# Two attention and feed-forward layers in one launch: the last four units of the first feed-forward worked off by batch

## The edit

F0's units 0 to 11 stay as they are. Units 12 to 15 are worked off as eight items of 256 tokens each: 12 to 15 for batch 0, then 12 to 15 for batch 1, so that F0 has 20 items in place of 16 units. Batch 0's part of `Y_BANK` is whole after item 15; batch 1's last four items add into a bank of their own (5), and VectorE adds the two parts. Batch 0's copy, turn, residual, row statistics and inverse root stand in the order of work before item 19's silu, product and low half. Batch 1's stand in pass c, behind batch 0's first projections. Five of the low halves of F1's weights move on GpSimd from behind the last five units to behind items 3, 5, 7, 9 and 11. Four matmuls that only kept TensorE busy between F0 and pass c are gone. The load of ScalarE's Exp table moves behind batch 0's `c_inputs`. On VectorE, batch 0's half of pass c's setup moves behind `rows_in`, batch 1's half and the output norm's rows behind the last `c_reciprocals` ahead of slot 0, and `c_low(1)` behind the first two `c_masked`.

```diff
...
+OUT_IN_HALVES = {"f0": 4, "f1": 0}
...
-        self.gated = [u for u in range(self.units) if self.pattern[u] is not None]
+        cut = self.units - OUT_IN_HALVES[name]
+        self.items = [(u, slice(0, TOK)) for u in range(cut)]
+        self.items += [(u, slice(b * NT, (b + 1) * NT)) for b in range(NB) for u in range(cut, self.units)
+                       if OUT_IN_HALVES[name]]
+        self.parts = len(self.items)
+        self.gated = [i for i, (u, _) in enumerate(self.items) if self.pattern[u] is not None]
...
-        def b_bank(u):
+        def b_bank(L, u):
+            if L is L0 and u >= L.parts - 2:
+                return bank[B_BANKS[u - L0.parts + 2]]
             return bank[B_BANKS[u] if u < 3 else X_BANK if u == 3 else B_BANKS[(u - 1) % 3]]
-        Y_TURNED = (X_BANK, 5)
-        C_BANKS = (A_BANKS[(L0.units + 1) % 2], B_BANKS[(L0.units - 1) % 3])
+        Y_TURNED, LAST_Y = {L0.name: (6, 5), L1.name: (X_BANK, 5)}, 5
+        C_BANKS = (A_BANKS[(L0.parts + 1) % 2], B_BANKS[0])
...
-        START_BANK = dict(zip(START, (5, 2, 6, 4, 6, 1, 4, 6, 0, 5)))
+        START_BANK = dict(zip(START, (7, 2, 6, 4, 6, 1, 4, 6, 0, 5)))
...
-        N_BANKS, L_BANKS = (7, 3), (1, 3)
...
                 w0_lo_part(u)
             for n in range(len(WA_PIECES)):
                 wa_lo_part(n)
-            for u in range(L0.units):
+            def root_of_rows(b, own_count):
+                pool.wait_ge(r_given, 3 + b)
+                inverse_root(rs[:, 1, 2 * b:2 * b + 2], mv[:, 2 * b:2 * b + 2, 1], 2, own_count, 1.0 + LN_EPS,
+                             LN_EPS * LN_EPS).then_inc(r_made, 1)
+            for u in range(L0.parts):
+                if u == L0.parts - 1:
+                    root_of_rows(0, 8)
                 h_low(L0, u)
-                if u >= L0.units - W1_IN_L0:
-                    w1_lo_part(u - L0.units + W1_IN_L0)
+                if u % 2 and u // 2 in range(1, 1 + W1_IN_L0):
+                    w1_lo_part(u // 2 - 1)
             rest = list(range(W1_IN_L0 + W1_IN_START, L1.units))
...
+            inverse_root(rqb[:, 1, 0:H1], ss[:, 0, :], H1, 9, least=1e-24).then_inc(pool_own, 1)
             pool.wait_ge(c_ctx_read, 2)
-            pool.wait_ge(pool_own, 9)
+            pool.wait_ge(pool_own, 10)
             keys = kc32[:, :].rearrange("p (h c) -> p h c", h=H1)
             pool.tensor_tensor(keys, keys, rqb[:, 1, 0:H1].unsqueeze(2).to_broadcast([P, H1, C1]), ALU.mult)\
                 .then_inc(c_kcn, 1)
+            root_of_rows(1, 11)
...
-                        pe.wait_ge(S.h, u - 3 if u < 7 else u - 2)
+                    if i >= 4:
+                        late = L is L0 and i >= L.parts - 2
+                        pe.wait_ge(S.h, i - 3 if i < 7 else i - 1 if late else i - 2)
...
-                def down(u):
+                def down(i):
+                    u, part = L.items[i]
                     w, at = L.width[u], L.at(u) + 2 * L.width[u]
-                    pe.wait_ge(S.hi, u + 1)
-                    if u == 0:
+                    apart = L is L0 and part.start > 0
+                    first, to = L.parts - OUT_IN_HALVES[L.name] if apart else 0, bank[LAST_Y if apart else Y_BANK]
+                    pe.wait_ge(S.hi, i + 1)
+                    if i == 0:
                         pe.wait_ge(S.silu, 3)
+                    if apart and i == first:
+                        pe.wait_ge(S.gated, L.gated_through(L.first_unit[-1] - 1))
                     for q, (wt, ht) in enumerate(((w_hi, h_hi), (w_lo, h_hi), (w_hi, h_lo))):
                         if q == 2:
-                            pe.wait_ge(S.lo, u + 1)
-                        mm = pe.matmul(bank[Y_BANK][:, :], wt[0:w, at:at + P], ht[0:w, u % HS_BUFS, :],
-                                       start=(u == 0 and q == 0), stop=(u == L.units - 1 and q == 2))
+                            pe.wait_ge(S.lo, i + 1)
+                        mm = pe.matmul(to[:, part], wt[0:w, at:at + P], ht[0:w, i % HS_BUFS, part],
+                                       start=(i == first and q == 0), stop=(i == L.parts - 1 and q == 2),
+                                       skip_group_check=True)
                     mm.then_inc(S.down, 1)
+                def y_turn(b, count):
+                    pe.wait_ge(S.y_read, count)
+                    for t in range(2):
+                        a = b * NT + t * P
+                        mm = pe.transpose(bank[Y_TURNED[L.name][b]][:, t * P:(t + 1) * P], acc[:, a:a + P], eye[:, :])
+                    mm.then_inc(S.y_turned, 1)
...
-                for u in range(L.units):
+                for u in range(L.parts):
                     if L is L0 or u >= EARLY_UPS:
                         up(u)
+                    if L is L0 and u == L.parts - 1:
+                        y_turn(0, 1)
...
+                for v in range(L.parts):
+                    if L.down_slot(v) >= L.parts:
+                        if L is L0 and v >= L.parts - 2:
+                            c_context(v - L.parts + 2)
                         down(v)
-                for b in range(NB):
-                    pe.wait_ge(S.y_read, b + 1)
-                    for t in range(2):
-                        a = b * NT + t * P
-                        mm = pe.transpose(bank[Y_TURNED[b]][:, t * P:(t + 1) * P], acc[:, a:a + P], eye[:, :])
-                    mm.then_inc(S.y_turned, 1)
+                if L is L1:
+                    for b in range(NB):
+                        y_turn(b, b + 1)
+                return y_turn
...
-                    free = {("p", "k", 0): (S_OF[L0.name].x, NB), ("p", "v", 0): (c_tq, 1)}
+                    free = {("tk", 0, 2): (S_OF[L0.name].x, NB), ("p", "v", 0): (c_tq, 1)}
                     if w in free:
                         pe.wait_ge(*free[w])
...
                             mm = pe.transpose(bank[to][:, t * P:(t + 1) * P], xn[:, 2 * b + t, :], eye[:, :])
                         mm.then_inc(done, 1)
-            def pass_c():
+            def pass_c(y_turn):
+                S = S_OF[L0.name]
+                pe.wait_ge(S.gated, len(L0.gated))
+                pe.wait_ge(S.y_read, 2)
                 turn_rows(0)
                 keep_clock_up(1, parts=2, to=2)
                 pe.wait_ge(c_hi, 1)
                 for _, _, t in START[:2]:
                     pe.matmul(bank_of(("p", "k", t))[:, :], kv_lo[:, t * P:(t + 1) * P], wa_hi[:, INNER:2 * INNER],
                               start=False, stop=True).then_inc(c_proj, 1)
-                turn_rows(1)
-                for w in START[2:]:
+                for w in START[2:4]:
+                    c_work(w)
+                y_turn(1, 3)
+                for w in START[4:]:
                     c_work(w)
                 c_scores(0, 0)
                 c_scores(0, 1)
+                turn_rows(1)
                 for w in RAMP:
                     c_work(w)
...
             pe.wait_ge(rw_ready, 1)
             pe.wait_ge(c_clo, 1)
-            ffn(L0, w0_hi, w0_lo, lambda u: pe.wait_ge(w0_lo_made, u + 1))
-            keep_clock_up(4, to=1)
-            pass_c()
+            y_turn = ffn(L0, w0_hi, w0_lo, lambda u: pe.wait_ge(w0_lo_made, u + 1))
+            pass_c(y_turn)
             ffn(L1, w1_hi, w1_lo, lambda u: pe.wait_ge(w1_lo_made, u + 1))
...
+                        act.wait_ge(S.down, i - HS_BUFS + 1)
+                    act.copy(h_hi[0:w, i % HS_BUFS, part], h32[0:w, i % H_BUFS, part]).then_inc(S.hi, 1)
+                def y_in(b):
+                    part = slice(b * NT, (b + 1) * NT)
+                    act.wait_ge(S.down, L.parts - OUT_IN_HALVES[L.name])
+                    act.copy(acc[:, part], bank[Y_BANK][:, part]).then_inc(S.y_read, 1)
...
-                for u in range(L.units):
+                for u in range(L.parts):
+                    if L is L0 and u == L.parts - 1:
+                        y_in(0)
                     silu(u)
...
-                    for v in range(L.units):
+                    for v in range(L.parts):
                         if L.high_slot(v) == u:
                             h_high(v)
+                    if L is L0 and u == L.parts - 1:
+                        y_in(1)
...
                     act.wait_ge(c_kvc, 1)
                     act.activation(sq[:, 1, :], bank[C_BANKS[0]][:, :], ACT.Square).then_inc(c_ctx_read, 1)
                     act.copy(kc32[:, :], bank[C_BANKS[0]][:, :]).then_inc(c_ctx_read, 1)
-                    act.activation(warm[:, :], tg[:, 0:1], ACT.Exp)
-                act.wait_ge(S.down, L.units)
-                for b in range(NB):
-                    part = slice(b * NT, (b + 1) * NT)
-                    act.copy(acc[:, part], bank[Y_BANK][:, part]).then_inc(S.y_read, 1)
+                if L is L1:
+                    for b in range(NB):
+                        y_in(b)
...
             def pass_c():
                 c_context_in()
                 c_inputs(0)
+                act.activation(warm[:, :], tg[:, 0:1], ACT.Exp)
```

(124 more changed lines are left out.)

18 lines of the change are left out of this document (5 added, 13 removed).

## What the kernel has to compute

```python
x = x + jnp.tanh(g_xattn[0]) * _L0_xattn_ref(_layernorm(x), ctx_1024, mask0, ...)     # pass a
x = x + jnp.tanh(g_ffn[0]) * _L0_ffn_ref(_layernorm(x), router_w, router_b, w1, w3, w2)  # F0
x = x + jnp.tanh(g_xattn[1]) * _L1_xattn_ref(ctx_1024, _layernorm(x), mask1, ...)     # pass c
x = x + jnp.tanh(g_ffn[1]) * _L1_ffn_ref(_layernorm(x), Wg, routing_bias, W1, W2, W3, Ws1, Ws2, Ws3)  # F1
...
# F0: 4 experts of 512 hidden each, top 2 of 4 by a softmax router
h = jax.nn.silu(jnp.einsum('td,edf->etf', xf, w1)) * jnp.einsum('td,edf->etf', xf, w3)
expert_out = jnp.einsum('etf,efd->etd', h, w2)
out = jnp.einsum('te,etd->td', gates, expert_out)
...
# pass c: 8 heads of 64; keys are 256 token rows and 64 context rows, q and k of unit length
x = layer_norm(x, ln_x_w, ln_x_b); latents = layer_norm(latents, ln_l_w, ln_l_b)
q = l2norm(latents @ Wq) * q_scale
k, v = split(concatenate([x, latents]) @ Wkv); k = l2norm(k) * k_scale
out = layer_norm(softmax(q @ k.T * 8 + mask) @ v @ Wo, ln_o_w, ln_o_b)
```

## The kernel as it stood

| what | value |
|---|---|
| measured, median of 3 runs (lowest to highest) | 211.2 us (210.99 to 212.57) |
| the profiled execution: its time, and the span of its slowest core | 212.1 us, 210.3 us |
| spans of the eight cores | 207.9 to 210.3 us |
| mean granted TensorE clock, eight cores | 0.974 to 0.997 |
| busy share PE, DVE, ACT, POOL | 87%, 63%, 61%, 62% |
| 40.0 to 58.0 us (F0, middle): busy PE, DVE, ACT, POOL; clock | 17.26, 12.29, 16.31, 14.32 us; 1.00 |
| 61.0 to 71.5 us (F0, end) | 9.64, 6.74, 6.99, 10.36 us; 1.00 |
| 71.5 to 77.4 us (into pass c) | 5.44, 5.03, 1.87, 5.40 us; 1.00 |
| 77.4 to 88.0 us (pass c, batch 0's first work) | 8.35, 7.63, 7.56, 5.05 us; 0.84 |
| low half of h, 128x512, POOL | 1.30 us each |
| low half of a unit of F1's weights, POOL | 1.01 to 1.04 us each |
| 128x512 on ACT (silu, rounding), on DVE (product, gate) | 0.60 and 0.61, 0.69 and 0.69 us |
| pass c's setup on DVE, for one batch: memset, mask row; the output norm's two rows, once | 0.27 us, 0.77 to 0.84 us; 0.47 us |

### Its profile

The page is one execution under the profiler, slowest core; times in us unless marked ns, Lnnn a source line. Parts: engine busy times, 40 slices in busy tenths (PEclk is TensorE's granted clock), DMA queues, the critical chain, the costliest instruction groups (busy, mean ns, idle before and its releaser), DMA issues.

```text
span 210.3 us, 3062 instructions; the slowest of 8 cores (207.9 to 210.3 us)
## 1 busy us (share of the span) xinstructions
PE 182.1 (87%) x943; PEld 131.1 (62%) x943; DVE 132.0 (63%) x352; ACT 127.9 (61%) x280; POOL 130.6 (62%) x148
## 2 busy tenths in 40 slices
PE   0488889989999796999988898799789999999982
PEld 0356738768888455745664575567556888888851
DVE  1538536687657777686775767565678566566541
ACT  3049627999784827688995778841366354544531
POOL 0459963869669975359847399952024946556461
PEclk9999999999999998799999999999999999999998
DMA  5899999900000000000000000000000000000001
GB/s 110 189 264 299 332 311 325 319 16 0 3 2 0 0 0 3 2 0 2 0 3 0 0 0 0 5 0 3 0 0 0 0 2 3 0 0 0 0 6 50
DMA packets 4995, 11.83 MB, mean 56 GB/s; under 512 B 497, under 2 KB 2290, under 8 KB 4850
## 3 DMA queue, kind: packets, MB, share of 16 engines
q1 hardware_dynamic: 4258, 10.07, 15.9%
q0 software_dynamic: 144, 1.18, 1.7%
q10 hardware_dynamic: 576, 0.38, 0.9%
HBM read 11.36 MB, written 0.26 MB: 55 GB/s over the span
## 4 chain that ended last, share of the span: by engine, by line
PE 47%; DVE 16%; ACT 16%; POOL 9%; issue 8%; DMA 2%; POOLq 1%; ACTq 0%; DVEq 0%
PE bank L742 16%; PE bank L753 9%; ACT sc L1194 5%; POOL h_lo L509 4%; DVE sc L1579 4%; PE bank L935 2%; DMA ctxr<-in_ctx 2%; PE bank L611 2%; ACT sq L1156 2%; PE bank L818 2%; ACT act_t L1095 2%; DVE small L1583 2%; PE bank L874 2%; POOL rs L497 2%; ACT h_hi L1104 1%
## 5 line engine op out<-in xcount | busy, mean ns | idle before, releaser
L509 POOL TENSOR_TENSOR h_lo<-h,h_hi 128x512 fp32r<-128x512 f32 (+1 forms) x40 | 51.3, 1294 | 32.7 <-ACT h_hi L1104 31.9
L486 POOL TENSOR_TENSOR w_lo<-w_raw,w_hi 128x384 fp32r<-128x384 f32 (+1 forms) x40 | 39.8, 1014 | 10.4 <-DVE g L1458 3.7
L1472 DVE TENSOR_TENSOR h<-act_t,bank 128x512 f32<-128x512 f32 (+1 forms) x38 | 26.0, 687 | 23.6 <-ACT act_t L1095 23.5
L1095 ACT ACTIVATE act_t<-bank 128x512 f32<-128x512 f32 (+1 forms) x40 | 23.7, 598 | 25.4 <-PE bank L742 25.3
L517 POOL TENSOR_TENSOR sc<-sc,small 128x320 f32<-128x320 f32 x32 | 22.8, 736 | 14.7 <-DVE small L1590 14.2
L742 PE MATMUL bank<-xs_hi,w_hi 128*128 128x512 f32 (+1 forms) x74 | 29.5, 398 | 1.6 <-ACT act_t L1095 1.4
L742 PE MATMUL bank<-xs_hi,w_lo 128*128 128x512 f32 (+1 forms) x74 | 29.1, 393 | 0.0
L742 PE MATMUL bank<-xs_lo,w_hi 128*128 128x512 f32 (+1 forms) x74 | 29.0, 395 | 0.0
L1483 DVE TENSOR_TENSOR h<-h,bank 128x512 f32<-128x512 f32 (+1 forms) x38 | 25.6, 686 | 3.5 <-DVE h L1472 0.5
L1104 ACT CAST h_hi<-h 128x512 fp32r<-128x512 f32 (+1 forms) x40 | 24.2, 614 | 4.6 <-DVE h L1472 2.2
L1194 ACT ACTIVATE sc<-sc,small,rqb 128x320 f32<-128x320 f32 x32 | 20.7, 649 | 6.1 <-DVE small L1583 6.1
(11 more groups left out here) (225 smaller groups left out, 332.1 us busy)
## 6 DMA issues: line engine op xcount, KB each, us to landing
w_raw<-in_w SPq DMA_DIRECT2D x7, 576.0 KB, 20.1
w_raw<-in_w SPq DMA_DIRECT2D x8, 384.0 KB, 8.8
sel<-in_sel POOLq DMA_DIRECT2D x1, 1152.0 KB, 11.9
wa_raw<-in_wa SPq DMA_DIRECT2D x2, 384.0 KB, 11.9
w_raw<-in_w SPq DMA_DIRECT2D x1, 573.0 KB, 23.3
x_res<-in_x SPq DMA_DIRECT2D x2, 128.0 KB, 5.8
wA<-in_wA SPq DMA_DIRECT2D x1, 256.0 KB, 4.4
wo<-in_wo SPq DMA_DIRECT2D x1, 256.0 KB, 10.3
```

Source lines behind the costliest of these rows:

```text
L486: return pool.tensor_tensor(lo[:, at:at + width], raw[:, at:at + width], hi[:, at:at + width].bitcast(F32), ALU.subtract)
L509: pool.tensor_tensor(h_lo[0:w, u % HS_BUFS, :], h32[0:w, u % H_BUFS, :], h_hi[0:w, u % HS_BUFS, :].bitcast(F32), ALU.subtract).then_inc(S. ...
L1095: act.activation(act_t[0:w, u % 2, :], a_bank(u)[0:w, :], ACT.Silu).then_inc(S.silu, 1)
L1472: ins_ = dve.tensor_tensor(h, a, b, ALU.mult)
```

## Expected

It took TensorE to set F0's pace to about 61 us, then GpSimd, then a serial stretch to batch 0's first operand; 3.1 - 0.2 - 0.5 - 1.5 = 0.9 us gain gave 210.3 us, range 208.2 to 212.2.

## On the chip

New time over old: 1.013, so slower.

The changed kernel took 214.14 us (median of 4 runs, 213.80 to 214.19), the kernel before 211.25 us: a ratio of 1.013 (95% interval 1.010 to 1.016), slower by 2.9 us, where 210.3 us was forecast. In the profiled execution the slowest core's span is 212.4 us (before: 210.3), the eight cores lie between 211.1 and 212.4 us, and TensorE's mean granted clock is 0.961 to 0.985 (before: 0.974 to 0.997). One execution further down (229.6 us, the kernel before with one wait more) fell into a slower state, with the cores of one die at a granted clock of 0.81 to 0.86, and is left out of its median.

A forecast was written before the change was run, and what follows sets the result against it.

The forecast's parts named there:

- splitting the last units costs TensorE no rate: End of F0: 256-column matmuls start 0.12 us apart, so splitting should cost TensorE nothing in rate.
- head start: F0's end to pass c: batch 0's first operand made near 73.7 in place of 76.80, a gain of 3.1 us.
- batch 1's residual and statistics ahead of the norms: VectorE ahead of the k norms: some 1.3 us enter, most hides behind TensorE's turns, 0.2 us stays.
- the sum: Net gain over F0's end and pass c: 3.1 - 0.2 - 0.5 - 1.5 = 0.9 us.
- batch 1's low part between the masks: VectorE between slot 0's first masks: costs about 0.5 us.
- the setup ahead of slot 0: VectorE ahead of slot 0: 1.5 us with its 0.77 us mask row, counted in full as ScalarE waits there.
- the strongest way to end slower: F0: moved weight halves stall downs, clock falls earlier without filler matmuls; 3 us more gives 213.3; slower by over 1%: 0.15.

The follow-up runs named there:

- both edits: Changed kernel with GpSimd's pass c weight halves held back until the norms are done and batch 1's setup moved behind the k scaling: 211.18 us against 211.32 before.

## Review

### Why the prediction was wrong

The main cause of the loss: the new order put GpSimd's weight halves beside VectorE's norms of batch 0, and VectorE's operations wait there for GpSimd's (the lockout). Three operations of 0.2 us took 0.9 us each, TensorE stood idle for 3.5 us until the scaled k was there, and its clock fell to 1.2 GHz for the turns and scores that followed, on all eight cores. The same overlap put into the kernel before, with nothing else changed, cost it 3.0 us (214.45 against 211.44); the one core of that run that kept its clock lost about 2 us, so some 2 us are the lockout's own and the rest is the low clock. The second cause is the setup block ahead of slot 0: moved to where VectorE idles, with nothing else changed, it gave 1.6 us back (212.51 against 214.14).

Holding the weight halves back until the norms were done took the median span of a core from 211.45 to 208.8 us, but the kernel, which goes by its slowest core, only from 214.14 to 213.40: in each execution one or two cores still took 211.2 us or more, and on one of them the clock was 0.75 from 100 to 110 us, in the middle of slot 0's work. With both edits the kernel took 211.18 us against 211.32 before. The loss of 2.9 us is gone, but there is still no gain.

Point by point:

- The forecast said that splitting the last units costs TensorE no rate and that the last up ends near 68.9 us, the last down near 73 and batch 0's first operand starts near 73.7. The trace has 68.6, 73.1 and 73.4. This part was right: a head start of 3.4 us against 3.1 forecast.
- It said that of batch 1's residual and statistics ahead of the norms only 0.2 us stay, as TensorE's turns hide the rest. This step failed: 0.8 us stayed ahead of the norms, and TensorE's turns hid nothing. The rows it was read from are of the slowest core, the only one whose clock was low there (0.61 from 82 to 86 us), so that TensorE was late itself. On the seven other cores of the kernel before TensorE already waited 0.27 us for the scaled k, and in the changed kernel the q turns and the v projection were done by 81.4 us.
- The same step left out GpSimd. Batch 1's root stands ahead of the weight halves and waits for batch 1's statistics, so it moved the halves from 78.56 us, where VectorE summed squares, to 80.97, into the norms. The wait for the norms that stands ahead of the fourth half kept the last two clear, not the first three. The three operations took 2.1 us longer for it, a term that the sum did not have, and the low clock came with it: four spare matmuls in the idle stretch kept the clock up and gave 1.3 us back (212.83 us). The kernel before already showed the lockout: its `nmr`, an operation on 128x2, took 0.99 us beside a GpSimd operation of 1.04 us, and 0.16 us without one.
- It priced batch 1's low part between the masks at 0.5 us. In the changed kernel it cost nothing that shows: VectorE still waited 0.27 us for ScalarE behind it. With both edits in, it is on the chain, and TensorE waits 2.0 us for it ahead of slot 1's scores on six of eight cores. What stood in the way in the changed kernel was batch 1's operand on ScalarE, 0.8 to 1.1 us ahead of the first exponential, which the sum did not hold. Turning batch 1's rows earlier took that wait away and gained nothing (214.80 us), as slot 1's scores were then late at the low clock.
- It counted the setup ahead of slot 0 in full, 1.5 us. Measured: 1.6 us. A part of this is probably the lockout again, and the forecast held it unseen: the mask row of 0.77 us that it used ended 0.06 us after a GpSimd operation of 1.01 us did. The block takes 1.46 us ahead of slot 0, beside GpSimd's operations, and 1.00 us (its mask row 0.42) where it was moved to and GpSimd's halves end in the middle of it.
- It named as the strongest way to end slower that weight halves stall F0's downs and that the clock falls without the filler. The clock did fall, but behind the idle stretch in pass c; F0's last up still ended at 68.6 us. The direction was there, at 213.3 us; the place was not.

On the lockout the Trainium skill, in "SBUF — State Buffer", section "SBUF: two separate sides", says of the port pair that VectorE and GpSimd share: "The shared pair is an **exclusive lock**, not a bandwidth split", held for a whole instruction, where VectorE's operation has two SBUF inputs (against a GpSimd operation that reads SBUF) or runs in a two-port mode. This case agrees: 0.87 to 0.95 us in place of 0.2 beside halves of 0.98 us, one VectorE operation per half, while the four operations that scale k, with one input in PSUM, took 1.41 us together beside the last two halves, so that none of them waited for a half. Most of the blocked operations have two SBUF inputs. Two kinds have one, a step on int32 in the norms (0.92 us in place of 0.18) and the output norm's rows (2.03 us for two in place of 0.47); by that rule they would be in a two-port mode, which no view here names.

Two things stay open. Why the clock falls on some cores and not on others that run the same program and idle about as long is not shown. And what keeps the order with both edits from using its head start is read from its trace, not from a run that changed it: batch 1's residual and statistics still stand ahead of the norms; the weight halves, now behind the norms, meet the setup block, whose last two rows take 2.03 us in place of 0.47; TensorE waits for batch 1's low part; and the clock falls behind that wait (0.67 from 90 to 95 us on core 1 while TensorE was busy all through).

### What to carry to other kernels

A head start for one batch only counts as far as the other engines' order lets it through: after moving work, list for each engine what now runs beside what, also where neither waits for the other, and do so again after each correction. Small VectorE operations with SBUF inputs should not meet GpSimd's long elementwise ones where something waits for them; a guard that was placed for the old order has to be moved with it. Before counting on slack, look whether other cores than the slowest have it. On several cores the slowest one decides, so idle time of TensorE ahead of dense work is a risk even where a typical core gains.

### What the runs showed of the hardware

A 128x32 VectorE operation of 0.19 us took 0.87 to 0.95 us beside a GpSimd subtraction of 0.98 us, and not more than one such operation ran per GpSimd instruction. A one-input operation on 128x32 int32 was held the same way (0.92 us in place of 0.18, in the kernel before with the overlap), and two one-input operations on 128x128 took 2.03 us together in place of 0.47 beside such subtractions. TensorE's clock was at 1.00 before an idle stretch of 2.5 to 3.5 us and on most cores at the 1.2 GHz level in the matmuls after it: eight k turns took 1.97 us, eight scores 2.50 us. One core idled 2.48 us and kept 1.00 (1.32 and 1.35 us). With the weight halves held back and the setup left in place, cores that ran the same program differed by 3 us in span (208.5 to 211.7), and the longest was the one whose clock fell late, in slot 0.
